# Recommendation tower: one-hot compares in halves, and a new order in the first table splits

**Trace summary.** One profiled execution on the slowest core, in us unless ns is written; L12 is line 12 of the kernel. 1 busy time (PEld: TensorE's weight loads), 2 busy tenths in 40 slices (PEclk: granted clock), 3 DMA queues, 4 the chain that ended last, 5 costly groups with the idle time before them and its releaser, 6 DMA issues. The chain is left out here.

```text
span 388.6 us, 9370 instructions
## 1 busy us (share of the span) xinstructions
PE 364.7 (94%) x2924; PEld 348.1 (90%) x2924; DVE 211.0 (54%) x792; ACT 241.0 (62%) x713; POOL 275.8 (71%) x290
## 2 busy tenths in 40 slices
PE   3988989799999999999998999989999998999987
PEld 1978979699899999999897999979999997999885
DVE  7897566614756456453666346463564543840344
ACT  5546678545766676665765566656667666567562
POOL 5777777777777777777777777777777777777400
PEclk9999999989999999999999999999999999999999
DMA  8954612222131322213213132122314214111100
GB/s 228 264 147 110 179 55 84 57 74 71 51 89 52 89 57 63 76 51 67 79 51 91 55 83 58 57 84 55 86 55 89 57 51 94 56 48 57 41 2 1
DMA packets 23434, 30.24 MB, mean 78 GB/s; under 512 B 12722, under 2 KB 16378, under 8 KB 23385
## 3 DMA queue, kind: packets, MB, share of 16 engines
q0 software_dynamic: 9056, 18.56, 18.6%
q1 hardware_dynamic: 14329, 11.09, 10.3%
HBM read 29.59 MB, written 0.05 MB: 76 GB/s over the span
## 5 line engine op out<-in xcount | busy, mean ns | idle before, releaser
L403 POOL DMA_INDIRECT rows<-in_tbl,gather_ids x283 | 275.0, 972 | 88.6 <-issue 86.0
L731 ACT ACTIVATE gram_sb<-gramp 27x104 f32<-27x104 f32 x488 | 121.6, 249 | 72.5 <-PE gramp L523 67.3
L908 DVE TENSOR_SCALAR onehot<-ids_all 125x256 fp32r<-125x256 f16 x512 | 130.2, 315 | 62.9 <-PE lookp L453 58.4
L523 PE MATMUL gramp<-features 128*123 128x104 f32 x992 | 122.7, 269 | 3.3 <-ACT features L731 1.8
L523 PEld LDWEIGHTS gramp<-features 128*123 128x123 f32 x992 | 116.3, 187 | 5.4 <-issue 5.1
L453 PE MATMUL lookp<-onehot,table_hi 125*128 125x256 f32 x512 | 78.9, 295 | 2.7 <-DVE onehot L908 2.7
L453 PE MATMUL lookp<-onehot,table_lo 125*128 125x256 f32 x512 | 75.6, 291 | 0.0
L453 PEld LDWEIGHTS lookp<-onehot,table_hi 125*128 125x128 f32 x512 | 66.9, 193 | 5.8 <-DVE onehot L908 5.1
L453 PEld LDWEIGHTS lookp<-onehot,table_lo 125*128 125x128 f32 x512 | 66.0, 192 | 0.0
L919 DVE STREAM_TRANSPOSE gram_sb<-gram_sb 128x832 f32<-128x832 f32 (+2 forms) x18 | 17.1, 948 | 61.7 <-issue 44.0
L731 ACT ACTIVATE features<-fillp 128x512 f32<-128x512 f32 (+1 forms) x64 | 34.7, 547 | 8.7 <-PE fillp L494 8.2
(11 more groups left out here) (86 smaller groups left out, 247.8 us busy)
## 6 DMA issues: line engine op xcount, KB each, us to landing
rows_by_row<-in_tbl SPq DMA_DIRECT2D x640, 0.5 KB
rows<-in_tbl,gather_ids POOLq DMA_INDIRECT x283, 2.5
ids_all<-ids_dram SPq DMA_DIRECT2D x8, 250.0 KB
features<-in_tbl SPq DMA_DIRECT2D x4, 448.0 KB
ids_all<-ids_dram SPq DMA_DIRECT2D x12, 125.0 KB
rows<-in_r_dense_x SPq DMA_DIRECT2D x16, 64.0 KB, 4.2
rows<-in_tbl SPq DMA_DIRECT2D x2, 448.0 KB
w_sb<-in_W_top SPq DMA_DIRECT2D x1, 512.0 KB, 5.0
```

What stands on the lines that cost most here:

```text
L403: pool.indirect_dma_start(rows[:, t, SLOTS.index(f), :], None, tables[f], bass.IndirectOffsetOnAxis(ap=gather_ids[:, s * 2 + t, f:f + 1], ...
L523: last = pe.matmul(bank[0:GW, q * 4 * GC:(q + 1) * 4 * GC], quad.rearrange("d j f -> d (j f)")[:, 0:GW], quad[:, :, 0:GC], start=True, sto ...
L731: return act.activation(o, i, ACT.Copy)
L908: last = dve.tensor_scalar(onehot[:, k % HOTS, c, :], ids_all[0:RP, g, j, :], float(c), None, ALU.is_equal)
```

**Starting point.**

| what | before |
|---|---|
| time, median of 3 runs | 391.81 us (391.31 to 392.46) |
| time of the profiled execution, and its span | 390.72 us, span 388.6 us |
| TensorE busy, over the span | 364.7 us (94%) |
| VectorE busy | 211.0 us (54%) |
| ScalarE busy | 241.0 us (62%) |
| GpSimd busy | 275.8 us (71%) |
| granted TensorE clock, whole span | 0.996 |
| granted TensorE clock, 72 to 80 us | 0.79 |
| granted TensorE clock, 208 to 216 and 248 to 256 us | 1.00 and 1.00 |
| first and last gather start | 4.2 us, 364.3 us |

**Task.**

```python
e = jnp.stack([tbl_0[ids[:, 0]], ..., tbl_25[ids[:, 25]]], axis=1)        # 2048 x 26 x 128
combined = jnp.concatenate([e, r_dense_x[:, None, :]], axis=1)            # 27 rows of 128
z = jnp.einsum('bfd,bgd->bfg', combined, combined)[:, _TRIU_I, _TRIU_J]   # 351 pairs
h = jnp.concatenate([z, r_dense_x], axis=1)
h = jnp.maximum(h @ W_top1 + b_top1, 0.0)                                 # 479 -> 512
h = jnp.maximum(h @ W_top2 + b_top2, 0.0)                                 # 512 -> 256
y = h @ W_top3                                                            # 256 -> 1
```

**Change tried.** Three things. From the second superblock on, each compare of 256 columns becomes two of 128 columns. At the start the build of the first one-hot matrix comes ahead of table 0's subtraction on VectorE, and that subtraction now reads the high part from PSUM like those of the other tables, so TensorE makes one more copy (`copy_high(0)`) and makes the next one between the two halves of lookup 0. The order on ScalarE changes with it (the numbers of a group are drained one step earlier), and the zero fills of the padding columns and the rounding of the identity move in VectorE's order.

```diff
--- before.py
+++ after.py
@@ -458,8 +458,9 @@
             def copy_high(k):
 
                 pe.wait_ge(hi_ready, k + 1)
-                pe.wait_ge(lo_ready, k)
-                if k == 1:
+                if k > 0:
+                    pe.wait_ge(lo_ready, k)
+                if k == 0:
                     pe.wait_ge(ident_r_made, 1)
                     pe.wait_ge(row_ids_ready, 1)
                 for h in range(2):
@@ -469,9 +470,11 @@
                 last.then_inc(hi_copied, 1)
 
             def first_lookup(k):
-                if k + 1 < NO:
+                if 0 < k < NO - 1:
                     copy_high(k + 1)
                 for n in range(4):
+                    if k == 0 and n == 2:
+                        copy_high(1)
                     lookup_part(0, k, n)
 
             def rows_fill(s, t, g):
@@ -705,8 +708,10 @@
             last.then_inc(ids_transposed, 1)
             pe.wait_ge(ids_ready, 1)
             pe.wait_ge(ident_made, 1)
-            for g in range(NL):
+            for g in range(NL - 1):
                 ids_fill(0, 0, g)
+            copy_high(0)
+            ids_fill(0, 0, NL - 1)
             for k in range(NO - 2):
                 first_lookup(k)
             for g in range(3):
@@ -858,15 +863,16 @@
             act.wait_ge(ids_rows_zeroed, 1)
             copy(ids_rows[0:SUPER * NT, :].rearrange("k (t q j) -> k t j q", j=4, q=QUADS),
                  idsp.rearrange("k (t j q) -> k t j q", j=4, q=QUADS)).then_inc(ids_ready, 1)
+            drain_ids(0, 0)
             for k in range(NO):
 
                 act.wait_ge(table_loaded[k], 32)
                 copy(table_hi[:, k], table_raw[k]).then_inc(hi_ready, 1)
-                if k in AT:
-                    drain_ids(0, AT.index(k))
                 if k == 0:
                     act.activation(row_ids[:, :, :], idsp.rearrange("k (t c) -> k t c", t=2), ACT.Copy,
                                    scale=float(ROW_BYTES)).then_inc(row_ids_ready, 1)
+                if k < NL - 1:
+                    drain_ids(0, k + 1)
                 if k in (3, 5):
 
                     drain_lookup(0, 0, k // 2 - 1)
@@ -904,9 +910,11 @@
                     dve.wait_ge(looked_up, s * NO + k - HOTS + 1)
                 elif k == 0 and s > 0:
                     dve.wait_ge(looked_up, s * NO)
+                pieces = [slice(0, SB)] if s == 0 else [slice(0, P), slice(P, SB)]
                 for c in range(CH):
-                    last = dve.tensor_scalar(onehot[:, k % HOTS, c, :], ids_all[0:RP, g, j, :],
-                                             float(c), None, ALU.is_equal)
+                    for at in pieces:
+                        last = dve.tensor_scalar(onehot[:, k % HOTS, c, at], ids_all[0:RP, g, j, at],
+                                                 float(c), None, ALU.is_equal)
                     if c == CH // 2 - 1:
 
                         last.then_inc(onehot_half, 1)
@@ -1039,26 +1047,23 @@
             for k, f in enumerate(ONEHOT + [BY_ROW]):
                 last = dve.tensor_copy(ids_half[:, :, k::NT], gather_ids[:, :, f].rearrange("p (s t) -> p t s", t=2))
             last.then_inc(ids_cast, 1)
+            dve.tensor_copy(ident_r[:, :], ident[:, :]).then_inc(ident_r_made, 1)
             dve.memset(h1[:, :, :], 0.0).then_inc(w1z_zeroed, 1)
             dve.memset(h2[:, :, :], 0.0).then_inc(w1z_zeroed, 1)
+
+            def split(k):
+                dve.wait_ge(hi_copied, k + 1)
+                dve.tensor_tensor(table_lo[:, k], table_raw[k], hi_copy.rearrange("p h (c d) -> p (h c) d", d=D),
+                                  ALU.subtract).then_inc(lo_ready, 1)
+
+            build(0, 0)
+            split(0)
             zero_pads(1)
-            dve.tensor_copy(ident_r[:, :], ident[:, :]).then_inc(ident_r_made, 1)
-
-            def split(k):
-                if k == 0:
-                    dve.wait_ge(hi_ready, 1)
-                    high = table_hi[:, 0]
-                else:
-
-                    dve.wait_ge(hi_copied, k)
-                    high = hi_copy.rearrange("p h (c d) -> p (h c) d", d=D)
-                dve.tensor_tensor(table_lo[:, k], table_raw[k], high, ALU.subtract).then_inc(lo_ready, 1)
-
+            for k in range(1, NO):
+                split(k)
+                build(0, k)
             dve.wait_ge(ids_transposed, 1)
             zero_pads(0)
-            for k in range(NO):
-                split(k)
-                build(0, k)
             superblock(0)
             for s in range(1, SUPER):
                 superblock(s)
```

**Forecast.** The prediction took GpSimd's gathers and TensorE to share the limit, the gather stream setting the pace up to TensorE's last wait for rows. Sum: 391.8 - 1.35 - 1.4 + 0.5 = 389.5 us, range 387.0 to 392.2.

**After the run.** Change in run time: +1.3%.

The changed kernel takes 395.88 us (median of 4 runs, 395.44 to 397.97), the kernel before 391.56 us beside it (390.90 to 392.46): ratio 1.013, 95% interval 1.0082 to 1.0178. It is slower, by 4.3 us. The profiled execution took 395.44 us, its span is 393.0 us in place of 388.6.

A forecast was written before the change was run, and what follows sets the result against it.

The forecast's parts named there:

- Two engines share the limit: Whole kernel: GpSimd's gather stream sets the pace up to TensorE's last wait for rows; time given back returns, up to about 6 us.
- the terms of the sum: Whole kernel: 1.35 us and 1.4 us given back by gathers, about 0.5 us lost to TensorE's one-hot waits.
- Table 0's subtraction: At the start: its two SBUF operands stretch one gather to 2.29 us; reading the high part from PSUM gives back 1.35 us.
- Half-length compares give back about a fifth: Other gathers: they average 0.03 us over 0.94, some 7 us in all; compares VectorE leaves sooner give back 1.4 us.
- Halves cost VectorE: Compares of 128 columns: 0.3 to 0.5 us more per table, mostly hidden in VectorE's idle time; about 0.5 us lost.
- The first splits move about 1 us later: At the start: the extra TensorE copy and ScalarE's order delay splits about 1 us; TensorE's later gather waits should absorb it.
- the way to the other side: Gathers unslowed by compares, costlier halves, a longer TensorE wait lowering its clock: 1.35 us lost, 1.5 added, 393.3 us; slower 0.15.

**Why the prediction was wrong.**

The forecast was 389.5 us (387.0 to 392.2), faster; measured were 395.88 us.

The main cause of the slowdown is SyncE's queue. From it VectorE gets the row numbers for the one-hots of the second four tables of the last superblock, at a time that the queue's own string of row loads sets (640 of them, about 0.39 us each, with hardly a wait from 45 us on). TensorE came to that one-hot 3.4 us earlier than before, found the numbers over 1 us later than before, sat idle for 5.9 us, and worked at half its clock when it went on. With that one hand-over of numbers moved one batch of 16 row loads earlier and all the rest of the change in place, the kernel takes 386.43 us in place of 395.88; with the same move on the kernel before it takes 389.81 us in place of 391.99.

- *Two engines share the limit, the gathers on GpSimd and TensorE, so what is given back to the gathers is given back at the end.* This was the step that failed. The gathers did gain, the last one starts 4.9 us earlier, and the span ended 4.4 us later. There was a third, SyncE, and the busy shares do not show it, for issuing transfers is not counted as busy. It already showed before the change: VectorE waited 6.06 us for row numbers at 327.8 us, and TensorE for the one-hot made of them, 0.98 and 0.39 us. The prediction read that wait as the price of slow compares and did not follow it to what VectorE itself was waiting for. With the last row numbers early in both kernels the change is worth 389.81 - 386.43 = 3.4 us, where the terms of the sum made 1.35 + 1.4 - 0.5 = 2.25 us. So it was not those terms that turned a gain into a loss, but the step from them to the end.
- *Table 0's subtraction, with both operands in SBUF, is what stretched one gather to 2.29 us.* The 1.35 us came back as forecast. With the new order at the start and whole compares that gather took 0.94 us; with the halves and the old order it took 2.24 us. The new order also moved the subtraction, from 7.18 to 9.61 us, and no run changed its operand alone. For the operand speaks that the subtractions of the seven other tables read PSUM, and no gather beside one took more than 1.04 us. Against it as the whole story: three subtractions of 126x512 that read both operands from SBUF, at 64.33 us in the changed kernel, lay over gathers of 0.95 and 0.96 us. The Trainium skill, page "SBUF — State Buffer", section "Who interferes with whom", says that a VectorE instruction with two SBUF inputs holds off a GpSimd instruction that reads SBUF; by that rule, the trace agrees at this place, and does not show it at 64 us. The same section says that the original probe saw no such stall of a DMA by `tensor_tensor`, and there the measurement here differs: 2.29 us against 0.94.
- *Half-length compares give back about a fifth of the other gathers' excess, 1.4 us.* Right in direction, and too small. From 45 to 320 us a gather takes 967 ns before, 952 ns after, 954 ns with the halves alone and 968 ns with the new order alone, so it is the halves. Over the 219 gathers of that stretch this is 219 x 0.015 = 3.3 us. With the 1.35 us of the one gather that makes most of the 4.9 us by which the last gather starts earlier.
- *Halves cost VectorE 0.3 to 0.5 us per table, mostly hidden; 0.5 us in all.* A little more per table, and hidden as forecast. From 45 to 320 us the sixteen compares of a table take 2.58 us in the mean and the eight took 2.04 us, 0.54 us more. With the last numbers early in both kernels TensorE waits 2.4 us for one-hots after the change and 1.3 us before it; one wait of 0.65 us, at 191 us, is new behind half-length compares, and the rest lies in the first 36 us, where all compares are whole. At the late wait the halves add 0.3 us (1.92 us from numbers to first lookup, in place of 1.61).
- *The first splits move about 1 us later, and TensorE's wait for gathers absorbs it.* The size was right (1.2 us at table 3; the first two moved by 2.4 and 2.2 us). TensorE's waits for gathered rows fell from 6.1 to 1.5 us, so for TensorE it was absorbed. For SyncE it was not: its first hand-over waits for the one-hot of table 3, its queue has hardly any slack, and it arrives at the end 1.4 us late (0.7 to 1.6 us late at 46 us, from one execution to the next). The run with the new order alone has the late hand-over (324.10 us), the one with the halves alone has nearly the old one (322.69 us, in place of 322.23).
- *Freed from its first wait, TensorE may wait longer in one piece later, and lose the clock there.* This was named as the way to the other side, with 393.3 us and a small chance, and it is what happened, at a place and from a cause that were not seen; its other parts, that the compares do not slow the gathers and that the 1.35 us are lost, did not come true. The stretch at 0.79 from 72 to 80 us is gone after the change; in its place stand 5.9 us of idle TensorE at 325 us and then a granted clock of 0.50 until past 336 us. The page "TensorE: Matmul & The Clock Gate" of the Trainium skill, section "What's actually happening", has just these two levels, 1.2 and 2.4 GHz, the lower one after idleness; the trace agrees. After waits of about 2 us the clock fell in some executions and not in others.

The 4.4 us of span in parts: the row numbers come 1.25 us later, the first half of the one-hot takes 0.3 us longer, and the work from the first lookup after the wait to the end takes 62.0 us in place of 59.2. The same work of the changed kernel took 58.7 us, at a granted clock of 1.00, when the row numbers came early, so the low clock is worth some 3 us. Without its fall the change would have cost about 1.6 us, an estimate, since the 3.4 us that TensorE had gained by 325 us were lost in the wait whatever the clock did. These shares are read from traces; the clock was not held up by itself in any run.

**What to carry to other kernels.**

Before a gain upstream is counted at the end, follow every wait that is left downstream one step further back, and look at the queues that only issue: they have no busy time on the page, but a timeline of the queue with no gaps is a schedule, and what it delivers does not come sooner. A speed-up that runs into such a fixed time can turn several short waits into one long one, and the long one can cost TensorE's clock too. Something that is moved later at the start is only free if every engine that depends on it has slack, not only the busiest one.

**What the runs showed of the hardware.**

- A compare of 128 columns cost about 63% of one of 256, not half: from 45 to 320 us 786 of them took 126.8 us, 0.161 us each, and 392 whole ones 100.1 us, 0.255 us each.
- A gather on GpSimd's queue mostly came in two lengths, 0.94 to 0.96 us and 1.02 to 1.04 us; a few took up to 1.25 us, and one 2.29 us. With halved compares there were fewer of the longer ones, though VectorE was busy longer: from 45 to 320 us the mean gather fell from 967 to 952 ns, while the compares took 126.8 us in place of 100.1.
- Two operands in SBUF did not stretch every gather beside them. The changed kernel at 64 us:

```profile
64.22 0.95 POOL L403 DMA_INDIRECT rows<-in_tbl,gather_ids  x1 [0.30 <-issue]
64.33 1.90 DVE L981 TENSOR_TENSOR w1z_lo<-h,w1z_hi 126x512 fp32r<-126x512 f32 x3
65.48 0.96 POOL L403 DMA_INDIRECT rows<-in_tbl,gather_ids  x1 [0.30 <-issue]
```

- The fall of the clock followed waits of TensorE of 2.25 us (the new order alone, at 210 us), 2.97, 3.25 and 5.94 us (at the late one-hot, in three kernels), and two pairs with little work between them, 2.08 and 0.66 us (before, at 73 to 76 us) and 1.35 and 1.01 us (the halves alone, at the same place). Single waits of 1.2 to 1.8 us (209 to 257 us, in three kernels) were followed by none. The kernel before with the last row numbers early had the same pair again, 2.16 and 0.64 us, and one of 1.01 and 1.90 us at 254 to 258 us, at a granted clock of 1.00 throughout. So what the waits were does not decide it alone.
